# Feed-forward tiles placed in the attention rounds of a recurrent attention kernel

**Profile.** One profiled execution on the slowest core, in us unless ns is written; L12 is line 12 of the kernel. 1 busy time (PEld: TensorE's weight loads), 2 busy tenths in 40 slices (PEclk: granted clock), 3 DMA queues, 4 the chain that ended last, 5 costly groups with the idle time before them and its releaser, 6 DMA issues. The chain is left out here.

```text
span 6539.9 us, 238815 instructions
## 1 busy us (share of the span) xinstructions
PE 5586.1 (85%) x100940; PEld 4338.6 (66%) x100940; DVE 4336.8 (66%) x8496; ACT 3021.1 (46%) x9393; POOL 1277.7 (20%) x1047
## 2 busy tenths in 40 slices
PE   4399978889888888898989888888888898888885
PEld 1278756667666666676767666666666676666664
DVE  6633356766676767676767677666767676667675
ACT  2133345454544545454445544444445454545443
POOL 0000022222212222222222221222222222212221
PEclk7699989999999999999999999999999999999998
DMA  1100010000000000000000000000000000000002
GB/s 45 43 10 6 6 32 16 23 16 19 16 23 16 19 16 16 23 13 23 16 23 13 22 16 23 16 19 16 23 13 16 23 16 20 16 23 14 22 16 87
DMA packets 198556, 135.70 MB, mean 21 GB/s; under 512 B 46656, under 2 KB 180544, under 8 KB 197056
## 3 DMA queue, kind: packets, MB, share of 16 engines
q1 hardware_dynamic: 195328, 116.01, 6.8%
q10 hardware_dynamic: 2176, 4.19, 0.2%
HBM read 108.63 MB, written 11.53 MB: 18 GB/s over the span
## 5 line engine op out<-in xcount | busy, mean ns | idle before, releaser
L1143 DVE SCALAR_TENSOR_TENSOR conv<-raw,cw,conv 128x512 f32<-128x512 f32 x1168 | 886.0, 785 | 4.5 <-ACT conv L1033 4.2
L952 PE MATMUL SC<-state,kq 128*128 128x256 f32 x2048 | 636.8, 437 | 167.6 <-DVE sz L1216 91.2
L797 POOL TENSOR_SCALAR_AFFINE_SELECT decay<-decay 128x1024 f32<-128x1024 f32 x130 | 142.0, 1093 | 2757.4 <-DMA decay<-g_rows 2757.4
L1106 ACT ACTIVATE o_squares<-o 128x128 f32<-128x128 f32 x1024 | 308.3, 301 | 788.1 <-DVE o L1247 788.1
L872 PE MATMUL LV<-t_c,off_c 32*32 32x32 f32 x33024 | 453.4, 197 | 228.9 <-issue 221.5
L872 PEld LDWEIGHTS LV<-t_c,off_c 32*32 32x32 f32 x33024 | 368.2, 109 | 334.4 <-issue 297.5
L811 POOL TENSOR_TENSOR inv<-u_c,where 128x1024 f32<-128x1024 f32 x129 | 303.0, 2349 | 1318.8 <-DVE u_c L1196 1318.8
L1089 ACT ACTIVATE o_in<-SC,st 128x128 f32<-128x128 f32 x1024 | 319.7, 363 | 510.1 <-PE SC L952 510.1
L952 PEld LDWEIGHTS SC<-state,kq 128*128 128x128 f32 x2048 | 376.9, 205 | 254.9 <-DVE sz L1216 108.8
L876 PE MATMUL LV<-w_c,u_c 32*32 32x32 f32 x33024 | 424.2, 199 | 69.6 <-issue 67.0
L876 PEld LDWEIGHTS LV<-w_c,u_c 32*32 32x32 f32 x33024 | 359.2, 111 | 177.7 <-issue 132.4
(11 more groups left out here) (168 smaller groups left out, 12704.9 us busy)
## 6 DMA issues: line engine op xcount, KB each, us to landing
decay<-g_rows SPq DMA_DIRECT2D x260, 256.0 KB, 4.3
w_raw<-in_w_kqv SPq DMA_DIRECT2D x17, 512.0 KB, 4.4
z_raw<-in_w_z SPq DMA_DIRECT2D x17, 256.0 KB, 4.3
wo<-in_w_out SPq DMA_DIRECT2D x17, 256.0 KB, 2.6
ffn_gate<-fg SPq DMA_DIRECT2D x8, 512.0 KB, 3.1
xb<-in_xT SPq DMA_DIRECT2D x8, 512.0 KB, 4.4
gb<-ffn_gate SPq DMA_DIRECT2D x8, 512.0 KB, 5.9
out<-gb ACTq DMA_DIRECT2D x8, 512.0 KB, 6.2
```

The source lines that it names most:

```text
L952: pe.matmul(SC[k][:, 0:2 * P], kq[f][:, c, k, :], state[:].rearrange("q p j -> q (p j)"), start=True, stop=True).then_inc(full, 1)
L1106: ins = act.activation(o_squares[:, p, :], o[:, 2 * c + p, :], ACT.Square, accum_out=osq[:, 2 * c + p:2 * c + p + 1])
L1143: dve.scalar_tensor_tensor(out=conv_out(f, x), in0=frm, scalar=cw[:, x, tap:tap + 1], in1=conv_out(f, x), op0=ALU.mult, op1=ALU.add)\
```

**Timings so far.**

| | before |
|---|---|
| median of 3 runs | 6553.19 us |
| profiled execution, own time | 6541.71 us |
| its span | 6539.9 us |
| granted TensorE clock, mean | 0.946 |
| PE (TensorE) busy | 5586.1 us, 85% |
| DVE (VectorE) busy | 4336.8 us, 66% |
| ACT (ScalarE) busy | 3021.1 us, 46% |
| POOL (GpSimd) busy | 1277.7 us, 20% |
| moved by DMA | 135.70 MB |
| instructions | 238815 |

**Task.**

```python
# x: (4, 1024, 256) f32
xn = layernorm(x)
# attention: 16 key heads of 128, two value heads each; a state of 128 x 256 a head
qkv = conv4(xn @ W_qkv.T); z = xn @ W_z.T
beta, decay = sigmoid(xn @ W_b.T), exp(-softplus(xn @ W_a.T + dt_bias) * exp(A_log))
for t in range(1024):                       # each sequence, each head
    delta = (v[t] - k[t] @ state) * beta[t]
    state = state * decay[t] + outer(k[t], delta)
    o[t] = q[t] @ state
s = (rmsnorm(o) * norm_w * silu(z)) @ W_out.T      # a sum over all heads
# feed-forward: 256 -> 2048 -> 256, 4-bit weights with a scale for every 32
Wg, Wu, Wd = dequant(gate), dequant(up), dequant(down)
ffn = (gelu(xn @ Wg.T) * (xn @ Wu.T)) @ Wd.T
out = x + s * silu(ffn)
```

**Modification.** The feed-forward stage keeps only the decoding of its weights and writes them to DRAM (`wt_dram`), tile by tile; it also fills `y_dram` with zeros. Attention now does one inner tile in each round: steps `wt` (load the tile's weights), `ga` and `up` (gate and up products), `ih` (split into high and low part), `dn` (down product for each half of the outputs, added up in `acc`) and, every sixteenth round, `fin` (gate and store). They use the two PSUM banks `PJ` of the projections. The sum over heads lies in DRAM; `yl` loads a span of it, `ys` stores it, and the last stage loads it again. The list `STEPS` has a new order and new distances, and the loop is over pairs of heads with 16 rounds written out.

```diff
@@ round_steps: the whole list is replaced
-        (("z",), 0), (("qk", 1), 1), (("zsplit",), 1), (("lv", 11), 0), (("split", 0), 3), (("b1", 0), 0),
-        (("lv", 0), 1), (("split", 2), 3), (("tap", V1_, 2), 1), (("load",), 2), (("b2", 0), 0), (("tap", K_, 1), 2),
...
+        (("z",), 0), (("tap", V0_, 1), 1), (("proj", K_), 2), (("qk", 0), 1), (("stats",), 1), (("lv", 11), 0),
+        (("b1", 0), 0), (("lv", 0), 1), (("place",), 1), (("tap", V1_, 2), 1), (("tap", V0_, 0), 1), (("b2", 0), 0),
+        (("zsplit",), 1), (("tap", K_, 2), 2), (("lv", 1), 1), (("b3", 0), 0), (("lv", 2), 1), (("load",), 2),
+        (("tap", V1_, 1), 1), (("b1", 1), 0), (("split", 0), 3), (("split", 3), 2), (("qk", 1), 1), (("lv", 3), 1),
+        (("b2", 1), 0), (("wt",), 3), (("vtr", 0), 1), (("b3", 1), 0), (("tap", K_, 1), 2), (("lv", 4), 1),
+        (("b1", 2), 0), (("lv", 5), 1), (("b2", 2), 0), (("tap", V1_, 0), 1), (("proj", V0_), 2), (("b3", 2), 0),
+        (("lv", 6), 1), (("split", 2), 3), (("b1", 3), 0), (("tap", K_, 0), 2), (("fin",), 1), (("lv", 7), 1),
+        (("b2", 3), 0), (("tap", V0_, 2), 2), (("ga",), 2), (("b3", 3), 0), (("up",), 2), (("lv", 8), 1),
+        (("on",), 0), (("ktr",), 2), (("vtr", 1), 1), (("proj", V1_), 2), (("decay",), 2), (("ih",), 2),
+        (("lv", 9), 1), (("proj", Q_), 2), (("oT",), 0), (("tap", Q_, 2), 2), (("tap", Q_, 1), 2), (("split", 1), 3),
+        (("tap", Q_, 0), 2), (("exp", 0), 2), (("kback",), 2), (("lv", 10), 1), (("dn", 0), 2), (("y",), 0),
+        (("exp", 1), 2), (("kdec",), 1), (("wo",), 1), (("ys",), 0), (("dn", 1), 2), (("kk", 0), 2), (("kk", 1), 2),
+        (("yl",), 1), (("compact",), 2),
@@ run: the loop
-            with eng.Fori(0, HEADS) as h:
-                head_start(h)
-                with eng.Fori(0, LOOPED // 2) as pair:
...
+            with eng.Fori(0, HEADS // 2) as pair:
+                for r in range(0, 2 * HEAD_STAGES, 2):
+                    if r % HEAD_STAGES == 0:
+                        head_start(pair * 2 + r // HEAD_STAGES)
+                    base = eng.snap(pair * (2 * HEAD_STAGES) + r)
                     made = {}
                     for i in range(2):
+                        go(base, made, i, r + i, pair)
@@ SyncE
+                    elif s[0] == "wt":
+                        wait(sp, dn_full[1], at.done(2))
+                        sp.dma_start(wt[f][:].bitcast(F32).rearrange("q b r m -> q b (r m)"), wt_dram[at.tile]).then_inc(wt_in[f], 16)
+                    elif s[0] == "yl":
+                        wait(sp, yb_out[f], at.done(2, 8))
+                        sp.dma_start(yb[f][:], y_dram[:, :, bass.ds(tok, SPAN)]).then_inc(yb_in[f], 16)
+                    elif s[0] == "ys":
+                        for par in range(PAR):
+                            wait(sp, y_done[par], at.done())
+                        sp.dma_start(y_dram[:, :, bass.ds(tok, SPAN)], yb[f][:]).then_inc(yb_out[f], 16)
@@ TensorE
-                        before = {K_: (V1_, 1), V0_: (Q_, 1), V1_: (K_, 0), Q_: (V0_, 0)}[x]
-                        wait(pe, pj_free[before[0]], at.done(before[1]))
+                        if x == K_:
+                            wait(pe, acc_done[0], at.done(1))
+                        elif x == V0_:
+                            wait(pe, acc_done[1], at.done(1))
+                        elif x == V1_:
+                            wait(pe, gelu_done, at.done())
+                        else:
+                            wait(pe, inter_done, at.done())
...
+                    elif s[0] in ("ga", "up"):
+                        k = s[0] == "up"
+                        wait(pe, pj_free[V0_ if k else K_], at.done())
+                        wait(pe, wt_in[f], at.done(0, 8))
+                        own = at.ffn_tokens()
+                        for par in range(PAR):
+                            for n, (w, src) in enumerate(((2 * k, xhi), (2 * k, xlo), (2 * k + 1, xhi))):
+                                mm = pe.matmul(PJ[k][:], wt[f][:, w, par, :], src[:, par, own],
+                                               start=par == 0 and n == 0, stop=par == 1 and n == 2)
+                        mm.then_inc(up_full if k else ga_full, 1)
+                    elif s[0] == "dn":
+                        par = s[1]
+                        wait(pe, pj_free[Q_ if par else V1_], at.done())
+                        wait(pe, ilo_done, at.done())
+                        for n, (w, src) in enumerate(((4, ihi), (4, ilo), (5, ihi))):
+                            mm = pe.matmul(PJ[par][:], wt[f][:, w, par, :], src[:], start=n == 0, stop=n == 2)
+                        mm.then_inc(dn_full[par], 1)
@@ ScalarE
+                    elif s[0] == "ga":
+                        wait(act, ga_full, at.done())
+                        wait(act, inter_done, at.done(1))
...
+                        act.activation(gelu[:], PJ[0][:], ACT.Gelu_apprx_tanh).then_inc(gelu_done, 1)
+                    elif s[0] == "ih":
+                        wait(act, inter_done, at.done())
+                        act.activation(ihi[:], inter[:], ACT.Copy).then_inc(ihi_done, 1)
@@ VectorE
+                    elif s[0] == "up":
+                        wait(dve, gelu_done, at.done())
+                        wait(dve, up_full, at.done())
+                        dve.tensor_tensor(inter[:], gelu[:], PJ[1][:], ALU.mult).then_inc(inter_done, 1)
+                    elif s[0] == "ih":
+                        wait(dve, ihi_done, at.done())
+                        dve.tensor_tensor(ilo[:], inter[:], ihi[:].bitcast(F32), ALU.subtract).then_inc(ilo_done, 1)
+                    elif s[0] == "dn":
...
+                            dve.tensor_tensor(acc[:, par, :], acc[:, par, :], PJ[par][:], ALU.add)\
+                               .then_inc(acc_done[par], 1)
```

More of the change, by code:

```diff
@@ L54 @@
 BEFORE = 2
-LOOPED = 4
 ORDER = [K_, V0_, V1_, Q_]
@@ L69, in round_steps @@
[L69 to L73, removed]
@@ L86, in build @@
     ffn_dram = nc.dram_tensor("ffn_gate", [P, PAR, TOK], F32).ap()
+    wt_dram = nc.dram_tensor("ffn_weights", [NT, P, 6, 2 * P], F32).ap()
+    y_dram = nc.dram_tensor("attn_sum", [P, PAR, TOK], F32).ap()
     with ExitStack() as top:
@@ L90, in build @@
         norm_and_rates(nc, xT, w_ba, dt_bias, a_log, ident_c, sel_c, reset_c, xhi, xlo, g_dram, st_dram)
[L91 to L94, removed]
+        ffn_weights(nc, gate_q, gate_s, up_q, up_s, down_q, down_s, wt_dram, y_dram)
+        attention(nc, w_kqv, w_z, conv_w, norm_w, w_out, masks, ident_c, xhi, xlo, g_dram, st_dram, wt_dram, y_dram,
+                  ffn_dram)
+    combine(nc, xT, ffn_dram, y_dram, out)
 def norm_and_rates(nc, xT, w_ba, dt_bias, a_log, ident_c, sel_c, reset_c, xhi, xlo, g_dram, st_dram):
@@ L349, in _, with ffn_weights @@
                     pool.sem_clear(s)
-def feed_forward(nc, gate_q, gate_s, up_q, up_s, down_q, down_s, xhi, xlo, ffn_dram):
+def ffn_weights(nc, gate_q, gate_s, up_q, up_s, down_q, down_s, wt_dram, y_dram):
     with ExitStack() as ctx:
@@ L378, in feed_forward @@
         val = sb("val", [P, DC])
[L379 to L387, removed]
+        zeros = sb("zeros", [P, PAR, SPAN])
         q_in, s_in, dec, val_done, w_hi_done, w_lo_done = (sem(n) for n in (
             "q_in", "s_in", "dec", "val_done", "w_hi_done", "w_lo_done"))
-        gate_done, up_done, gelu_done, inter_done, ihi_done, ilo_done = (sem(n) for n in (
-            "gate_done", "up_done", "gelu_done", "inter_done", "ihi_done", "ilo_done"))
-        down_done, th_done, fg_done, fg_out = (sem(n) for n in ("down_done", "th_done", "fg_done", "fg_out"))
+        zeroed, wt_out, y_out = sem("zeroed"), sem("wt_out"), sem("y_out")
         packed = [gate_q, up_q, down_q]
@@ L399, in _, with store @@
             def _(sp):
+                def store(n):
+                    w, c = PIECES[n]
+                    sp.wait_ge(w_lo_done, 2 * n + 2)
+                    for k, src in ((0, w_hi[w]), (1, w_lo[w])):
+                        for par in range(PAR):
+                            frm = src[:, par, c * DC:(c + 1) * DC].bitcast(F32)
+                            if w < 2:
+                                to = wt_dram[c * NJ:(c + 1) * NJ, :, 2 * w + k, par * P:(par + 1) * P]
+                                frm = frm.rearrange("q (t m) -> q t m", m=P)
+                            else:
+                                to = wt_dram.rearrange("(j h) q b m -> h j q b m", h=2)[par]
+                                to = to[c * NJ // 2:(c + 1) * NJ // 2, :, 4 + k, :]
+                                frm = frm.rearrange("q (t m) -> q t m", m=2 * P)
+                            sp.dma_start(to.rearrange("t q m -> q t m"), frm).then_inc(wt_out, 16)
                 for n, (w, c) in enumerate(PIECES):
@@ L409, in _ @@
                                      scale_in[w][g:g + 1, cut].to_broadcast([GROUP, DC])).then_inc(s_in, 16)
[L410 to L414, removed]
+                    if n:
+                        store(n - 1)
```

(157 more changed lines are left out.)

18 lines of the change are left out of this document (5 added, 13 removed).

**Estimate beforehand.** The prediction took TensorE as attention's fullest engine, busy about 308 of 346 us, with idle gaps half fillable. Its sum, 6553 - 522 + 256 + 50 - 50 + 35 = 6322 us, gave 6320 us, range 6110 to 6600.

**Outcome.** The edit saved 4.6% of the run time.

The changed kernel takes 6255.76 us in the median of four runs (6236.61 to 6262.25), against 6557.68 us for the kernel before in the four runs beside it. The ratio is 0.9536, with a 95% interval of 0.9511 to 0.9561: 4.6% faster.

The account below looks back on a forecast made before the run.

Parts of the forecast that it names:

- The stage taken away, 522 us less: Feed-forward stage ahead of attention: 128 tiles of 4.08 us each no longer stand alone, about 522 us less.
- The tile added to the old round of 43.25 us, half of its 4.08 us hidden in idle time, 2.0 us more a round: Attention's 128 rounds: TensorE's idle time hides about half of each tile's matmuls; 2.0 us more a round, 256 us in all.
- Two table loads a round, 0.4 us for stalls: ScalarE and VectorE in each round: two 1.28 us table loads and added VectorE work stall TensorE 0.4 us, 50 us in all.
- The 2.7 us of VectorE work: VectorE in each round: product, low part and two adds bring 2.7 us more work, for which the engine has room.
- Fewer loop boundaries, 50 us less: Attention's loop: of 32 boundaries, where VectorE idled 69 us before clearing the state, 8 remain; about 50 us less.
- 35 us for storing and reading back: Outside the rounds: storing the weights and reading the sum back at the end add perhaps 35 us.

**Why the prediction was right, and where its reason was wrong.**

The prediction was 6320 us and the kernel took 6255.76: right in direction and within its range of 6110 to 6600. The main cause of the gain is not the one that it argued.

- **The cause.** With the list of steps alone put into the kernel before, and the feed-forward stage left in front, the time fell to 0.9662 of before (0.9636 to 0.9689), about 3.4% of the 4.6%. Its 128 rounds went from 5581 to 5408 us: TensorE's waits for the issue of an instruction, nearly all of which ended 1.2 to 2.1 us after a packet of instructions had landed, from 380 to 147 us, and rounds in which the granted clock was below full from 79 to 8. TensorE's busy time with the same matmuls fell by 109 us, its idle time by 65. Which of the list's moves does it is open. Moving the feed-forward tiles into the rounds, with new list and loop already there, gave a further 88 us (6343.6 to 6255.76). The tiles in rounds of the old order were not run.
- **The stage taken away, 522 us less.** Right: the first round begins 542.7 us earlier, the storing of the weights included.
- **The tile added to the old round of 43.25 us, half of its 4.08 us hidden in idle time, 2.0 us more a round.** This is the step that failed, though its number came out: rounds grew by 1.88 us. The round that the tile was added to had shrunk to 42.14 us with new list and loop, and the tile with its transfers cost 3.34 us, 82% of its matmul time; idle time fell only from 4.26 to 3.51 us. Two errors, a base 1.1 us too long and a price 1.3 us too low, nearly cancelled, which is luck. The base was wrong because the sum held no term for the new order. The half itself was near: with 12 of the tile's 18 matmuls left out, 1.57 of their 2.72 us came back (58%), and with its transfers cut the whole tile cost 2.2 us (rounds of 44.47 us, against 42.25 with the list alone on the same chip). What made the price too low is the next term.
- **Not in the sum: the transfers.** With the streams of weights and sum cut to small pieces the kernel took 0.9285 of before instead of 0.9536, 1.0 to 1.3 us a round. The prediction counted transfers only at the start and the end and put those in the rounds at nothing; they lengthened TensorE's waits for instructions.
- **Two table loads a round, 0.4 us for stalls.** Wrong in size: with a function that needs no load the time was 0.9549 of before instead of 0.9536, no change. The 2.7 us of VectorE work that the same term allowed for was not tried by itself.
- **Fewer loop boundaries, 50 us less.** Too high: VectorE's idle time before clearing the state fell by the 49 us expected (69.2 to 20.1), but the loop alone gave 29 us (ratio 0.9958): the first rounds of a head became 3.3 us shorter and most others longer. On top of the new list nothing could be seen (0.9675 with it, 0.9662 without).
- **35 us for storing and reading back.** The end grew by 16.5 us; the start is part of the 542.7.

Work fitted into another stage's gaps was thus the smaller part: 540 us of stage became 427 us of longer rounds and 23 us at the end.

**What to carry to other kernels.**

When a change replaces the order of the instructions along with what it announces, the order is a term of its own: run it alone, since here it carried 3.4 of 4.6%. Before counting idle time as room for more work, split it by what ends it: here the waits on the issue of instructions grew, from 108 to 255 us, when the tile came in. Count the transfers that come with the work, too: here they cost 1.0 to 1.3 us a round, half as much as the tile's matmuls. Sort the rounds by their granted clock before averaging them, and by their place in the head with it: by clock alone a round that fell below seemed 2.3 us longer, at equal places 1.2.

**What the runs showed of the hardware.**

A stop of TensorE of about 2 us in a run of small matmuls was followed by 3.48 us at a mean granted clock of 0.63, so that the same 64 matmuls took 1.08 us instead of 0.75. Of 84 falls of the clock in the rounds of the kernel before, 67 came within 6 us after a wait for the issue of an instruction. In the changed kernel 61 rounds with a fall took 46.9 us and 67 without 44.2, the wait ahead of the fall included. All 348 waits for issue in the rounds of the kernel before ended 1.16 to 2.02 us after a 16 KiB packet of instructions had landed. Transfers that no instruction waits for can still cost time: cutting 1.8 MB a round to about 0.2 MB brought TensorE's issue waits down by 88 us and the time by 2.6%; waits behind data traffic above 50 GB/s lasted 1.66 us, the others 0.52. Two table loads of 1283 ns in each round on ScalarE, busy 3298 of 5821 us, cost nothing that could be measured.
